# State-space slots: the output product behind the next tile's gate product, B and C projected as one block, the step projection in two parts, no drain between chunks

## The chip, the core and the metric

The kernel runs on one core of a Trainium2 chip. The metric is device time of one execution in microseconds (us). TensorE (PE in the profile) does matrix products and transposes into eight PSUM banks; VectorE (DVE), ScalarE (ACT) and GpSimd (POOL) do the rest; each engine runs its own list of instructions in order, and semaphores order them against each other.

## The reference, cut to what matters

A two-layer metaformer on 8 images of 1024 tokens with 256 channels. Only its first part, two stacked state-space blocks, is touched:

```python
zxbcdt = einsum('blc,pc->blp', h, wi)            # 512 gate z, 512 x, 64 B, 64 C, 8 steps dt
dt  = softplus(zxbcdt[..., -8:] + dtb)
xBC = silu(depthwise_conv(xBC, cw, taps=4, causal) + cb)
# per token: state s (8 heads, 64 x 64)
s = s * exp(dt * -exp(a_log)) + (dt * x) outer B
y = s . C + d_skip * x
y = y * silu(z);  y = y * rsqrt(mean(y*y) + eps) * nw
h = einsum('bld,cd->blc', y, wo)                  # output product
```

After it come expert layers, row attention and a graph layer, which are as they were.

## The kernel before

`mamba_layers` runs the two blocks over all eight images at once. The sequence is cut into eight tiles of 128 tokens ("chunks" c). In a chunk there are four steps (j: layer 0 on images 0 to 3, layer 0 on images 4 to 7, then layer 1 on each), and a step has four slots (i: one image's tile each). So a chunk has 16 slots, the stage 128. While a step runs, the projections and convolutions of the step one ahead are spread over its four slots (`ahead`): the turned input in slot 0, the B/C block, the step projection dt and the first two x blocks in slot 1, the other two in slot 2, the last convolution in slot 3.

The order of the work is written out by hand: each engine's block is a loop `Fori(0, TPB)` over chunks, its body unrolled over the 16 slots. On TensorE a slot is: from_state (L295, the state's part, into bank INTER), turn_y of the slot before (L302, transposes of y into TURN) and at once its output product (L308, into MISC, once ScalarE has copied yT, L473), from_chunk (L317, eight heads, into INTRA), then prepare of the next slot: the gate product (L271, into GATE), transposes of x (L277, into TURN), B transposed and C times B (L283, L284, into MISC, once the output product there has been used), then span_of (L291, L292, into LO and HI), the slot's share of the next step, and to_state (L326). The B/C block is projected by 64-row products L248 into the two halves of a bank so that odd and even images lie on different partitions; its taps have their own tables cw_bc and cb_bc. project_dt (L239) writes into bank LO, which ScalarE must have emptied (span_ready).

ScalarE's slot: copy_yT, scale_h in layer 0 (L479: the output product times 1/rms becomes the next layer's input), the tanh of chunk 4 in slot 3 (L454), tanh_z, copy_x, square, spans (L499, L500), then take_in for the blocks that have been projected (L440 to L446) and, in slot 1, dt_logs (L458, L460). VectorE's slot: decay_inter (L749), convolutions and activations (L705, L714), residual in layer 1 (L757), new_state (L789), finish (L779, L782), gate_z (L722), times_dt (L730), weigh (L739, and mix L743, which from_chunk needs), then dt_in, dt_out and convolutions of the step ahead. GpSimd multiplies by the decay (rise L601), adds the skip path (L582) and carries the convolution's edge between tiles. x_act of block 4 (L714, slot 3) is what the first transposes L277 of the next step wait for.

At a chunk's end each engine drains: TensorE turns y of slot 15 and does its output product inside the loop body, and slot 0 begins without either.

Of the kernel before, what the change touches and what calls it, by code (L numbers as in the profile page):

```python
# [14 lines left out]
P = 128  # L15
# [86 lines left out]
def mamba_layers(nc, d, X, ident, mean_after, rstd_after):  # L102
# [3 lines left out]
    with ExitStack() as ctx:  # L106
# [11 lines left out]
        cw = sb("cw", [P, LAYERS, XM, TAPS])  # L118
        cb = sb("cb", [P, LAYERS, XM])
        cw_bc = sb("cw_bc", [P, LAYERS, 2, TAPS])  # L120
        cb_bc = sb("cb_bc", [P, LAYERS, 2])
# [56 lines left out]
        N_LOADED = 16 * (3 * LAYERS + 10)  # L178
# [9 lines left out]
        class At:  # L188

            def __init__(self, c, k):  # L190
                self.c, self.k = c, k
# [21 lines left out]
        def _(sp):  # L213
# [6 lines left out]
            for tile_, name in ((norm_w, "norm_w"), (cw, "conv_w"), (cb, "conv_b"), (cw_bc, "conv_w_bc"), (cb_bc, "conv_b_bc"),  # L220
                                (ident, "ident"), (upto, "upto"), (after, "after")):
                sp.dma_start(tile_[:], d[name]).then_inc(S["weights_loaded"], 16)
# [6 lines left out]
        def _(pe):  # L229
# [6 lines left out]
            def project_dt(a):  # L236
                for i in range(QUAD):
# [3 lines left out]
                mm.then_inc(S["dt_proj"], 1)  # L241

            def project_bc(a):
                to = INTER[:, :].rearrange("p (m j t) -> p m j t", m=2, j=2)
                for m, o in enumerate((OB, OC)):
                    for e in range(2):
                        for k in range(KC):
                            mm = nc.tensor.matmul(to[NST * e:NST * (e + 1), m, :, :], w_in[a.l][:, k, o:o + NST],  # L248
                                                  hT[a.q][:, k, e::2, :], start=(k == 0), stop=(k == KC - 1))
                mm.then_inc(S["chunk_proj"], 1)  # L250
# [15 lines left out]
            def prepare(a, begun=True):  # L266
# [5 lines left out]
                mm.then_inc(S["z_done"], 1)  # L272
                if a.i == 0:
# [24 lines left out]
            def turn_y(a):  # L298
# [4 lines left out]
                mm.then_inc(S["y_turned"], 1)  # L303
                pe.wait_ge(S["yT_ready"], a.slots())
# [36 lines left out]
            project_dt(first)  # L341
# [13 lines left out]
            with pe.Fori(0, TPB) as c:  # L355
                for k in range(SLOTS):
                    a = At(c, k)
                    ahead = At(c, k + QUAD)
                    to_come = a.next()
                    if k == 0:  # L360
                        pe.wait_ge(S["chunk_in"], a.chunks(CHUNKS - 1))
                    elif a.i == 0:
# [5 lines left out]
                    else:  # L368
                        pe.wait_ge(S["chunk_in"], ahead.chunks(4))
                    from_state(a)  # L370
# [13 lines left out]
                    prepare(to_come)  # L384
# [17 lines left out]
                    elif a.i == 1:  # L402
                        pe.wait_ge(S["span_ready"], a.slots(1))
                        project_dt(ahead)
                        inter_bank_free(a)
                        project_bc(ahead)
# [12 lines left out]
                last = At(c, SLOTS - 1)  # L419
                pe.wait_ge(S["x_copied"], last.slots(1))  # L420
                pe.wait_ge(S["xdt_ready"], last.slots(1))
                turn_y(last)

        @block.scalar
        def _(act):
# [6 lines left out]
            def take_in(a, o, of, begun=True):  # L432
# [8 lines left out]
                if o == 0:  # L441
                    for m in range(2):
                        ins = nc.scalar.activation(pre[u][:, 2 * m:2 * m + 2, :], of[:, m * C:(m + 1) * C].rearrange("p (i t) -> p i t", i=2), ACT.Identity,
                                                   scale=cw_bc[:, a.l, m, TAPS - 1:TAPS], bias=cb_bc[:, a.l, m:m + 1])
                else:
                    ins = nc.scalar.activation(pre[u][:, :, :], of[:, :].rearrange("p (i t) -> p i t", i=4), ACT.Identity,  # L446
                                               scale=cw[:, a.l, o - 1, TAPS - 1:TAPS], bias=cb[:, a.l, o - 1:o])
                ins.then_inc(S["chunk_in"], 1)
# [76 lines left out]
            with act.Fori(0, TPB) as c:  # L525
                for k in range(SLOTS):
# [3 lines left out]
                    if k > 0:  # L530
                        before = At(c, k - 1)
                        copy_yT(before)
                        if before.l == 0:
                            scale_h(before)
# [21 lines left out]
                copy_yT(At(c, SLOTS - 1))  # L556

        @block.gpsimd
        def _(pool):
# [71 lines left out]
            with pool.Fori(0, TPB) as c:  # L631
# [21 lines left out]
                out_root(1, c, c * 2 + 2)  # L653

        @block.vector
        def _(dve):
# [39 lines left out]
            def convolve(a, o):  # L696
# [3 lines left out]
                dve.sem_inc(passed["dve"], 1)  # L700
# [1548 lines left out]
```

## Time and profile before

| | us |
|---|---|
| median of 3 runs (lowest to highest) | 5427.41 (5413.66 to 5429.45) |
| the profiled execution | 5426.9 |
| its span, first to last instruction | 5425.1 |
| busy TensorE / VectorE / GpSimd / ScalarE in the span | 4265.3 / 3035.1 / 1914.3 / 1354.0 |
| state-space stage in the span | 64 to 2371 |

In a row of a timeline the first number is the start in us from the span's start, the second the length of the run of equal instructions; a bracket names how long the engine was idle before and what ended it. An fp32 product counts as two instructions. Ends of matmuls overlap the next group's start a little, so sums are taken from start to start.

### The profile page before, as it was taken

The numbers are of one execution on the slowest core, as the hardware profiler recorded it, in microseconds if no ns is written. First come the engines' busy times: TensorE is split into PE (matmuls) and PEld (weight loads), VectorE is DVE, ScalarE is ACT, GpSimd is POOL, SyncE is SP. The second block draws the span as 40 slices with busy tenths as digits, with TensorE's granted clock in tenths as the row PEclk, the third lists the DMA queues.
The fourth block names the chain that finished last, engine by engine and source line by source line (L and its number), as shares of the span: only waits on it lengthen the run. The fifth ranks groups of instructions, "written<-read, shape, count | busy, mean of one in ns | idle before, by whom it ended". The sixth has DMA issues, their size and how long they took to land. (4 is left out here: it accounts for less than half of the span.)

```text
span 5425.1 us, 54844 instructions
## 1 busy us (share of the span) xinstructions
PE 4265.3 (79%) x16769; PEld 2647.8 (49%) x16769; DVE 3035.1 (56%) x4685; ACT 1354.0 (25%) x2530; POOL 1914.3 (35%) x1646
## 2 busy tenths in 40 slices
PE   6888888888888888879997842210688849999999
PEld 3545554545545554536665532210344426666666
DVE  5555556565656555564454469999677752122112
ACT  3434333434343333322221210000000002222222
POOL 2444444444444444420000028862777720000000
PEclk9999899898899898989997765555788879999999
DMA  2000000000000000001110010001000110000000
GB/s 89 1 1 1 1 1 1 1 1 1 1 1 1 1 1 1 1 21 42 36 45 7 0 62 16 0 0 8 6 6 6 6 33 8 8 8 12 8 8 12
DMA packets 72922, 62.52 MB, mean 12 GB/s; under 512 B 32502, under 2 KB 66618, under 8 KB 72250
## 3 DMA queue, kind: packets, MB, share of 16 engines
q1 hardware_dynamic: 61370, 56.45, 3.5%
q0 software_dynamic: 11264, 2.91, 1.0%
q8 instruction: 98, 1.61, 0.1%
q14 instruction: 190, 1.56, 0.1%
HBM read 49.88 MB, written 9.44 MB: 11 GB/s over the span
## 5 line engine op out<-in xcount | busy, mean ns | idle before, releaser
L1885 PE MATMUL se_b<-se_spread,se_is_lane 128*128 128x512 f32 (+1 forms) x1056 | 466.2, 582 | 113.2 <-DVE se_spread L1808 113.2
L2173 DVE SCALAR_TENSOR_TENSOR m_z<-m_by,m_gate_in,m_z 128x256 f32<-128x256 f32 x256 | 123.8, 484 | 672.9 <-PE m_by L2085 672.9
L2076 PE MATMUL m_bh<-m_tokT,gs_w 128*128 128x512 f32 x1024 | 453.0, 595 | 0.0
L2085 PE MATMUL m_by<-gs_w,m_hid 128*128 128x256 f32 x2048 | 452.6, 379 | 0.0
L308 PE MATMUL bank<-w_out,yT 128*128 128x256 f32 x1024 | 324.4, 472 | 152.4 <-ACT yT L473 144.5
L586 POOL TENSOR_TENSOR x_skip<-x_tok,d_half 128x512 f32<-128x512 f32 x129 | 164.3, 1274 | 722.7 <-ACT x_tok L491 722.7
L2085 PEld LDWEIGHTS m_by<-gs_w,m_hid 128*128 128x128 f32 x2048 | 386.6, 190 | 65.3 <-issue 15.3
L1885 PEld LDWEIGHTS se_b<-se_spread,se_is_lane 128*128 128x128 f32 x1056 | 203.9, 207 | 307.0 <-issue 307.0
L705 DVE SCALAR_TENSOR_TENSOR pre<-raw,cw,pre 128x512 f32<-128x512 f32 x396 | 343.5, 875 | 12.2
L308 PEld LDWEIGHTS bank<-w_out,yT 128*128 128x128 f32 x1024 | 232.3, 238 | 220.8 <-issue 183.4
L2141 ACT ACTIVATE m_hid<-m_bh,gs_b 128x512 f32<-128x512 f32 x256 | 175.9, 687 | 508.6 <-PE m_bh L2076 508.6
L2076 PEld LDWEIGHTS m_bh<-m_tokT,gs_w 128*128 128x128 f32 x1024 | 193.8, 191 | 223.0 <-issue 220.4
L743 DVE TENSOR_TENSOR mix<-span,bank 128x1024 f32<-128x1024 f32 x129 | 157.5, 1221 | 235.0 <-ACT span L500 235.0
L317 PEld LDWEIGHTS bank<-x_dt,mix 128*128 128x128 f32 x2048 | 270.3, 205 | 21.8 <-issue 12.4
L271 PE MATMUL bank<-w_in,hT 128*128 128x512 f32 x516 | 271.3, 651 | 1.6 <-ACT pre L446 1.6
L317 PE MATMUL bank<-x_dt,mix 128*128 128x64 f32 x2048 | 263.7, 285 | 4.0 <-issue 4.0
L1580 PE MATMUL te_bt<-ident,te_tok 128*128 128x128 f32 x128 | 31.5, 427 | 287.6 <-POOL te_tok L1542 287.6
L1736 POOL DMA_INDIRECT se_src_row<-gs_src_rows,se_src_at x176 | 233.8, 1328 | 64.1 <-issue 58.8
L1808 DVE TENSOR_TENSOR se_spread<-se_msg,se_is_tile 128x1280 f32<-128x1280 f32 x176 | 254.0, 1483 | 2.7
L254 PE MATMUL bank<-hT,w_in 128*128 128x512 f32 x528 | 254.4, 626 | 0.0
L601 POOL TENSOR_TENSOR rise<-upto,a_tok 128x1024 f32<-128x1024 f32 x130 | 246.5, 1896 | 8.9 <-DVE a_tok L694 6.8
L582 POOL TENSOR_TENSOR x_skip<-x_skip,y 128x512 f32<-128x512 f32 x128 | 173.7, 1357 | 190.1 <-DVE y L749 189.2
(335 smaller groups left out, 8050.3 us busy)
## 6 DMA issues: line engine op xcount, KB each, us to landing
m_w<-in_W SPq DMA_DIRECT2D x32, 512.0 KB, 4.2
X<-in_x SPq DMA_DIRECT2D x8, 1024.0 KB, 11.7
out<-X SPq DMA_DIRECT2D x16, 512.0 KB
gs_edge<-in_edges SPq DMA_DIRECT2D x1, 4096.0 KB
te_b_word<-in_edges SPq DMA_DIRECT2D x1, 4096.0 KB, 21.5
gs_w<-in_W SPq DMA_DIRECT2D x8, 512.0 KB
se_src_row<-gs_src_rows,se_src_at POOLq DMA_INDIRECT x176
se_dst_row<-gs_dst_rows,se_dst_at POOLq DMA_INDIRECT x176
```

The costliest lines, as they stand in the source:

```text
L254: mm = nc.tensor.matmul(to[:, :], w_in[a.l][:, k, OX + m * P:OX + (m + 1) * P], hT[a.q][:, k, :, :].rearrange("p i t -> p (i t)"), start=( ...
L271: mm = nc.tensor.matmul(GATE[:, :], hT[a.q][:, k, a.i, :], w_in[a.l][:, k, 0:DIN], start=(k == 0), stop=(k == KC - 1))
L308: mm = nc.tensor.matmul(MISC[:, 0:C], yT[:, m, :], w_out[a.l][:, m, :], start=(m == 0), stop=(m == XM - 1))
L317: mm = nc.tensor.matmul(INTRA[:, h * HD:(h + 1) * HD], mix[:, h, :], x_dt[:, h, :], start=True, stop=True)
L601: nc.gpsimd.tensor_tensor(rise[:, :, :], upto[:, :].unsqueeze(1).broadcast_to([P, HEADS, P]), a_tok[a.q][:, a.i, :].unsqueeze(2).broadcast ...
L705: ins = nc.vector.scalar_tensor_tensor(out=pre[u][:, at, :], in0=raw[u][:, at, k:k + P], scalar=scalar, in1=pre[u][:, at, :], op0=ALU.mult ...
L1736: pool.indirect_dma_start(out=row[u][:, c, :], out_offset=None, in_=rows, in_offset=bass.IndirectOffsetOnAxis(ap=at[u][:, c:c + 1], axis=0 ...
L1808: nc.vector.tensor_tensor(spread[c % RING][:, :, :], msg[u][:, c, :].unsqueeze(1).broadcast_to([P, DST_TILES, GM]), is_tile[u][:, c, :].un ...
L1885: mm = nc.tensor.matmul(bank[i][:, 0:w], is_lane[u][:, c, :], row[:, o:o + w], start=False, stop=False, skip_group_check=True)
L2076: mm = nc.tensor.matmul(bank_h[g % 2][:, :], w1[:, e, k, m * P:(m + 1) * P], tokT[:, k, :], start=(k == 0), stop=(k == KC - 1))
L2085: mm = nc.tensor.matmul(bank_y[y % 4][:, :], hid[e % 2][:, m, i * P:(i + 1) * P], w2[:, e, m, :], start=(m == 0), stop=(m == FM - 1))
L2141: nc.scalar.activation(hid[e % 2][:, m, :], bank_h[g % 2][:, :], ACT.Gelu, bias=b1[:, e, m:m + 1]).then_inc(S["h_free"], 1)
```

## The change

On TensorE turn_y no longer holds the output product: it becomes `project_out`, called from prepare behind the gate product. turn_y itself stands first in a slot. The loop body is a function `chunk`; chunk 0 is written out once ahead of the loop and slot 0 of the later chunks takes the turn, the output product and the residual of the last slot of the chunk before, so that the drain stands once, behind the loop. project_bc is now one 128-row product pair like an x block; the rearranging is done by VectorE's activation, in four pieces of 64 partitions. The taps of B/C come from the common table. project_dt is done in halves, behind x block 0 and behind x block 1; ScalarE does dt_logs behind take_in(1), VectorE dt_in behind the first convolution. VectorE finishes y ahead of the residual, and out_norm stands behind mix.

```diff
-            def project_dt(a):
-                for i in range(QUAD):
+            def project_dt(a, e):
+                for i in (2 * e, 2 * e + 1):
...
             def project_bc(a):
-                to = INTER[:, :].rearrange("p (m j t) -> p m j t", m=2, j=2)
-                for m, o in enumerate((OB, OC)):
...
+                project_x(a, XM, INTER)
...
                 mm.then_inc(S["z_done"], 1)
+                if behind:
+                    project_out(behind)
...
                 mm.then_inc(S["y_turned"], 1)
+
+            def project_out(a):
                 pe.wait_ge(S["yT_ready"], a.slots())
...
+            def chunk(c, begun):
                 for k in range(SLOTS):
...
+                    if drain:
+                        pe.wait_ge(S["x_copied"], a.slots())
+                        pe.wait_ge(S["xdt_ready"], a.slots())
+                        turn_y(before)
...
                     from_state(a)
-                    if k > 0:
-                        pe.wait_ge(S["x_copied"], a.slots())
-                        pe.wait_ge(S["xdt_ready"], a.slots())
-                        turn_y(At(c, k - 1))
                     from_chunk(a)
...
-                    prepare(to_come)
+                    prepare(to_come, drain, before if drain else None)
...
                     elif a.i == 1:
-                        pe.wait_ge(S["span_ready"], a.slots(1))
-                        project_dt(ahead)
                         inter_bank_free(a)
                         project_bc(ahead)
                         gate_bank_free(a)
                         project_x(ahead, 0, GATE)
+                        pe.wait_ge(S["span_ready"], a.slots(1))
+                        project_dt(ahead, 0)
                         pe.wait_ge(S["chunk_in"], ahead.chunks(0))
                         project_x(ahead, 1, INTER)
+                        project_dt(ahead, 1)
...
-                last = At(c, SLOTS - 1)
-                pe.wait_ge(S["x_copied"], last.slots(1))
-                pe.wait_ge(S["xdt_ready"], last.slots(1))
-                turn_y(last)
+            chunk(0, False)
+            with pe.Fori(1, TPB) as c:
+                chunk(c, True)
...
                         take_in(ahead, 0, INTER)
+                        take_in(ahead, 1, GATE)
                         dt_logs(ahead)
-                        take_in(ahead, 1, GATE)
                         take_in(ahead, 2, INTER)
...
+                    for m in range(2):
+                        for e in range(2):
+                            of, to = (slice(NST * n, NST * (n + 1)) for n in (m, e))
+                            ins = nc.vector.scalar_tensor_tensor(out=bc_act[a.q][to, m, :, :], in0=tanh[0][of, e::2, :], scalar=1.0,
+                                                                 in1=pre[0][of, e::2, :], op0=ALU.add, op1=ALU.mult)
...
+                    finish(a)
+                    if k > 0 or begun:
                         if before.l == 1:
                             residual(before)
-                            if before.i == 3:
-                                out_norm(before)
                         if before.e == 1:
                             new_state(before)
-                    finish(a)
```

TensorE before, from the last span product of slot 1 into slot 2 (REGISTER_ALU is bookkeeping for waits):

```order
L292 MATMUL bank<-rise,after 128x512
L239 MATMUL bank<-w_in,hT 128x8 x8
L248 MATMUL bank<-hT,w_in 64x256 x8
L254 MATMUL bank<-hT,w_in 128x512 x2
L409 REGISTER_ALU
L254 MATMUL bank<-hT,w_in 128x512 x2
L326 MATMUL bank<-x_end,b_tok 64x512
L367 REGISTER_ALU
L295 MATMUL bank<-state_0,bc_act 128x512
L302 MATMUL bank<-ident,y 128x128 x4
L308 MATMUL bank<-w_out,yT 128x256 x4
L317 MATMUL bank<-x_dt,mix 128x64 x8
```

The same stretch of TensorE now (L290 was L292, L250 an x block or the B/C block, L240 the step projection, L300 the turn, L293 from_state, L308 still the output product):

```order
L290 MATMUL bank<-rise,after 128x512
L250 MATMUL bank<-hT,w_in 128x512 x4
L240 MATMUL bank<-w_in,hT 128x8 x4
L250 MATMUL bank<-hT,w_in 128x512 x2
L240 MATMUL bank<-w_in,hT 128x8 x4
L326 MATMUL bank<-x_end,b_tok 64x512
L300 MATMUL bank<-ident,y 128x128 x4
L293 MATMUL bank<-state_0,bc_act 128x512
L317 MATMUL bank<-x_dt,mix 128x64 x8
L267 MATMUL bank<-w_in,hT 128x512 x2
L308 MATMUL bank<-w_out,yT 128x256 x4
```

The step projection, once eight products ahead of the blocks, stands in two halves behind them; the turn stands ahead of from_state, and the output product behind from_chunk (L317) and the gate product (L267).

ScalarE before, slot 1 from the first take_in to the reload of the tanh table:

```order
L440 COPY raw<-bank 128x4x128
L443 ACTIVATE pre<-bank,cb_bc,cw_bc 128x256 x2
L458 ACTIVATE dt_exp<-dt_low 128x32
L460 ACT_TABLE_LOAD
L460 ACTIVATE dt_log<-dt_exp 128x32
L435 REGISTER_ALU
L440 COPY raw<-bank 128x4x128
L446 ACTIVATE pre<-bank,cb,cw 128x512
L435 REGISTER_ALU
L440 COPY raw<-bank 128x4x128
L446 ACTIVATE pre<-bank,cb,cw 128x512
L454 ACT_TABLE_LOAD
```

ScalarE now, the same stretch (L454 and L456 are take_in, L467 and L469 dt_logs, L463 the tanh of the blocks, L482 the copy of yT):

```order
L454 COPY raw<-bank 128x4x128
L456 ACTIVATE pre<-bank,cb,cw 128x512
L454 COPY raw<-bank 128x4x128
L456 ACTIVATE pre<-bank,cb,cw 128x512
L467 ACTIVATE dt_exp<-dt_low 128x32
L469 ACT_TABLE_LOAD
L469 ACTIVATE dt_log<-dt_exp 128x32
L454 COPY raw<-bank 128x4x128
L456 ACTIVATE pre<-bank,cb,cw 128x512
L463 ACT_TABLE_LOAD
L463 ACTIVATE tanh<-pre 128x512 x2
L482 COPY yT<-bank 128x512
```

The logarithm and its table load moved from behind the first take_in to behind the second, ahead of the third.

TensorE before, slot 3 up to the transposes of the next step's first tile and the B product:

```order
L295 MATMUL bank<-state_0,bc_act 128x512
L302 MATMUL bank<-ident,y 128x128 x4
L308 MATMUL bank<-w_out,yT 128x256 x4
L317 MATMUL bank<-x_dt,mix 128x64 x8
L383 REGISTER_ALU
L271 MATMUL bank<-w_in,hT 128x512 x2
L277 MATMUL bank<-ident,x_act 128x128 x4
L283 MATMUL bank<-ident,bc_act 128x128
L284 MATMUL bank<-bc_act 128x128
```

TensorE now, slot 3:

```order
L300 MATMUL bank<-ident,y 128x128 x4
L293 MATMUL bank<-state_0,bc_act 128x512
L317 MATMUL bank<-x_dt,mix 128x64 x8
L267 MATMUL bank<-w_in,hT 128x512 x2
L308 MATMUL bank<-w_out,yT 128x256 x4
L275 MATMUL bank<-ident,x_act 128x128 x4
L281 MATMUL bank<-ident,bc_act 128x128
L282 MATMUL bank<-bc_act 128x128
```

L308 moved from ahead of from_chunk to between the gate product and the transposes (L277, now L275).

## Rows read from the trace of the kernel before

**Rows 1.** state-space stage as window: length, busy PE PEld DVE ACT POOL, clock, DMA, GB/s

```profile
64.00:2371.00 2307.00, 1996.94 (x7938) 1178.28 (x7936) 1333.28 (x2352) 907.18 (x1826) 1017.14 (x1185) 0.90 0.00 1
```

**Rows 2.** costliest groups, the output product: busy, mean ns, idle before, releaser

```profile
L308 PE MATMUL bank<-w_out,yT 128*128 128x256 f32 x1024 | 324.4, 472 | 152.4 <-ACT yT L473 144.5
```

**Rows 3.** TensorE in order of time, slots 0 to 2: start, us, [idle <-releaser]

```profile
277.19 1.12 PE L295 MATMUL bank<-state,bc_act 64*128 64x512 f32 x2
...
290.04 1.12 PE L295 MATMUL bank<-state,bc_act 64*128 64x512 f32 x2 [0.27 <-ACT hT L429]
...
292.52 1.97 PE L308 MATMUL bank<-w_out,yT 128*128 128x256 f32 x8 [0.77 <-ACT yT L473]
...
299.84 1.02 PE L292 MATMUL bank<-rise,after 128*128 128x512 f32 x2
302.04 1.95 PE L239 MATMUL bank<-w_in,hT 128*128 128x8 f32 x16 [1.18 <-ACT span L500]
...
305.85 3.75 PE L254 MATMUL bank<-hT,w_in 128*128 128x512 f32 x8
309.53 1.07 PE L326 MATMUL bank<-x_end,b_tok 128*64 128x512 f32 x2
311.58 1.12 PE L295 MATMUL bank<-state,bc_act 64*128 64x512 f32 x2 [0.98 <-ACT pre L446]
...
314.61 1.97 PE L308 MATMUL bank<-w_out,yT 128*128 128x256 f32 x8 [1.31 <-ACT yT L473]
```

**Rows 4.** ScalarE in order of time, slot 1

```profile
307.44 0.23 ACT L458 ACTIVATE dt_exp<-dt_low 128x32 f32<-128x32 f32 x1
...
309.13 0.57 ACT L440 COPY raw<-bank 128x512 f32<-128x512 f32 x1
309.59 0.78 ACT L446 ACTIVATE pre<-bank,cb,cw 128x512 f32<-128x512 f32 x1
```

**Rows 5.** TensorE in order of time, end and return of a chunk

```profile
347.45 1.97 PE L308 MATMUL bank<-w_out,yT 128*128 128x256 f32 x8 [0.99 <-DVE mix L743]
351.44 1.12 PE L295 MATMUL bank<-state,bc_act 64*128 64x512 f32 x2 [2.03 <-issue]
...
354.78 1.11 PE L317 MATMUL bank<-x_dt,mix 128*128 128x64 f32 x4 [0.66 <-issue]
...
364.94 1.12 PE L295 MATMUL bank<-state,bc_act 64*128 64x512 f32 x2 [0.27 <-ACT hT L429]
```

**Rows 6.** VectorE in order of time, slots 1 and 2

```profile
307.75 2.71 DVE L705 SCALAR_TENSOR_TENSOR pre<-raw,cw_bc,pre 128x256 f32<-128x256 f32 x6 [3.21 <-ACT pre L443]
...
324.10 1.22 DVE L743 TENSOR_TENSOR mix<-span,bank 128x1024 f32<-128x1024 f32 x1 [1.48 <-ACT span L500]
325.23 1.59 DVE L714 SCALAR_TENSOR_TENSOR bc_act<-tanh,pre 128x512 f32<-128x512 f32 x1
326.74 0.68 DVE L714 SCALAR_TENSOR_TENSOR x_act<-tanh,pre 128x512 f32<-128x512 f32 x1
```

**Rows 7.** GpSimd in order of time, slot 2

```profile
324.38 1.90 POOL L601 TENSOR_TENSOR rise<-upto,a_tok 128x1024 f32<-128x1024 f32 x1
```

**Rows 8.** TensorE in order of time, slot 3

```profile
329.40 1.58 PE L295 MATMUL bank<-state,bc_act 64*128 64x512 f32 x2 [1.53 <-ACT pre L446]
...
333.68 3.48 PE L308 MATMUL bank<-w_out,yT 128*128 128x256 f32 x8 [1.65 <-ACT yT L473]
...
341.80 0.63 PE L277 MATMUL bank<-ident,x_act 128*128 128x128 f32 x4 [1.14 <-DVE x_act L714]
```

**Rows 9.** windows of slot 2 and of slot 3's start

```profile
311.60:329.40 17.80, 14.95 (x61) 8.69 (x61) 13.89 (x30) 8.05 (x14) 8.91 (x11) 1.00 0.00 1
329.40:333.00 3.60, 2.62 (x6) 1.00 (x6) 3.53 (x8) 1.66 (x6) 0.21 (x1) 0.57 0.00 0
```

**Rows 10.** ScalarE in order of time, a slot 3 of layer 0

```profile
1064.32 0.47 ACT L479 ACTIVATE h_in<-bank,r 128x256 f32<-128x256 f32 x1 [3.80 <-PE bank L308]
1064.97 0.63 ACT L454 ACTIVATE tanh<-pre 128x512 f32<-128x512 f32 x1 [0.18 <-ACT h_in L479]
```

More of the change, by code:

```diff
@@ L240, in project_dt @@
                                               start=(k == 0), stop=(k == KC - 1))
-                mm.then_inc(S["dt_proj"], 1)
+                if e == 1:
+                    mm.then_inc(S["dt_proj"], 1)
             def project_bc(a):
-                to = INTER[:, :].rearrange("p (m j t) -> p m j t", m=2, j=2)
-                for m, o in enumerate((OB, OC)):
[L246 to L250, printed above, removed]
+                project_x(a, XM, INTER)
             def project_x(a, m, to):
@@ L440, in take_in @@
                 nc.scalar.copy(raw[u][:, :, TAPS - 1:], of[:, :].rearrange("p (i t) -> p i t", i=4))
[L441 to L448, printed above, removed]
+                m = (o - 1) % CHUNKS
+                nc.scalar.activation(pre[u][:, :, :], of[:, :].rearrange("p (i t) -> p i t", i=4), ACT.Identity,
+                                     scale=cw[:, a.l, m, TAPS - 1:TAPS], bias=cb[:, a.l, m:m + 1]).then_inc(S["chunk_in"], 1)
             def tanh_chunk(a, o, begun=True):
@@ L524, in _, with chunk @@
             spans(first)
-            with act.Fori(0, TPB) as c:
+            def chunk(c, begun):
                 for k in range(SLOTS):
@@ L555, in _ @@
                         decay_factors(ahead)
-                copy_yT(At(c, SLOTS - 1))
+            chunk(0, False)
+            with act.Fori(1, TPB) as c:
+                chunk(c, True)
+            copy_yT(At(TPB, -1))
         @block.gpsimd
@@ L630, in _, with chunk @@
             to_end(first)
-            with pool.Fori(0, TPB) as c:
+            def chunk(c, begun):
                 for k in range(SLOTS):
@@ L652, in _ @@
                         out_root(0, c, a.c * 2 + 1)
-                out_root(1, c, c * 2 + 2)
+                    if k == 0 and begun:
+                        out_root(1, c - 1, c * 2)
+            chunk(0, False)
+            with pool.Fori(1, TPB) as c:
+                chunk(c, True)
+            out_root(1, TPB - 1, TPB * 2)
         @block.vector
@@ L829, in _, with chunk @@
             weigh(first)
-            with dve.Fori(0, TPB) as c:
+            def chunk(c, begun):
                 for k in range(SLOTS):
@@ L853, in _ @@
                     weigh(to_come)
-                    if a.i == 0:
-                        pass
-                    elif a.i == 1:
+                    if before.i == 3 and before.l == 1 and (k > 0 or begun):
+                        out_norm(before)
+                    if a.i == 1:
+                        convolve(ahead, 0)
                         dt_in(ahead)
-                        convolve(ahead, 0)
                         convolve(ahead, 1)
@@ L871, in _ @@
                             write_h(a.j - 2, (c + 1) & (TPB - 1), a.c * 2 + (a.j + 1))
-                last = At(c, SLOTS - 1)
-                residual(last)
-                out_norm(last)
-                new_state(last)
+            chunk(0, False)
+            with dve.Fori(1, TPB) as c:
+                chunk(c, True)
+            last = At(TPB, -1)
+            residual(last)
+            out_norm(last)
             dve.wait_ge(S["out_rstd_ready"], QUADS * TPB + 1)
```

73 lines of the change are left out of this document (40 added, 33 removed).

## The prediction

> **What bounds the kernel now.** I read first the busy times by stretch. The state-space stage, eight chunks of 16 slots, runs from 64 to 2371 us [rows 1]; what follows are later stages that the change does not touch. In its 2307 us TensorE is busy for 1997 at a mean granted clock of 0.90; VectorE (1333), GpSimd (1017) and ScalarE (907) are far below. So TensorE's order, its waits and its clock set the time. I take the chunk as its four steps of four slots (a.i = 0 to 3; the j-th step prepares the next one): 2307/8 = 288.4 us, less 6.3 us that the chunk's end costs (worked out below), over 4: a step takes 70.5 us.
>
> Then the groups by cost: the output product L308 waits 144.5 us in all for ScalarE's copy yT [rows 2]. That is the wait the change goes for. Then TensorE in order of time, through slots 0 to 2 of one step [rows 3]: the row at 277.19 is the start of slot 0 (from_state), 290.04 slot 1, 311.58 slot 2. The reader is to see the waits in brackets: 0.77 and 1.31 before L308, 1.18 before the step projection L239 (until ScalarE has emptied its bank), 0.98 before slot 2 (until chunk 2 has been taken in). Slot 2 ran wholly at the upper level, 2.4 GHz (1.00). Slot 3 is different: after its waits of 1.53 and 1.65 the clock is 0.57 of full, mostly 1.2 GHz [rows 9], L308 takes 3.48 instead of 1.97, and the transposes L277 still wait 1.14 us for VectorE's last x_act [rows 8]. From the end of mix in slot 2 (324.10 + 1.22 = 325.32) to that row (341.80), VectorE's chain sets the pace, 16.5 us, with slower TensorE work beside it [rows 6, 8].
>
> **The change, slot by slot.** Times are start to start on TensorE, without a clock loss, which is added after.
>
> Slot 0. The wait of 0.77 goes, since from_chunk and the gate product stand between the turned y and L308, and so does the 0.27 before slot 1 [rows 3], behind turn_y's 0.65 us (311.58 to 314.61 less the 1.31 of waiting and L295's 1.1). A new wait comes: prepare asks for out_used right after L308 and four transposes. On ScalarE (layer 0) the scaling of that product takes 0.47 us and a follower starts 0.18 later [rows 10]; with the same hop ahead of and behind it this is 0.47 + 2 x 0.18 + 0.2 = 1.0, less some 0.4 of transposes: 0.6. VectorE's residual in layer 1 has as long a row ahead of it; I take 0.6 there too. 12.85 - 0.77 - 0.27 + 0.6 = 12.4 us.
>
> Slot 1. To the last span matmul: 299.84 - 290.04 = 9.80, less 0.77, less turn_y's 0.65 (it now stands at the slot's end), plus 0.6: 9.0. From there the B/C block is one product of L254's kind, 1.84 us ((309.53 - 305.85)/2), and the order is block, x0, half of the step projection (1.95/2), x1, the other half: 1.0 + 3 x 1.84 + 1.95 = 8.5, and pipelined 8.4. The wait of 1.18 is hidden. But ScalarE now does the step's exponential and logarithm behind the second half and ahead of take_in(2): some 0.5 for two small VectorE instructions (an estimate by the 0.23 of the exponential on the same tile, and hops), 1.69 from exp to the next copy, 1.24 for take_in [rows 4]: chunk 2 is in at 8.4 + 0.5 + 1.7 + 1.2 = 11.8. TensorE stands ready after to_state and turn_y at 8.4 + 1.07 + 0.65 = 10.1. It waits 1.7 us where it waited 0.98. Slot 1: 20.8, against 21.54 in these rows.
>
> Slot 2 to the end of mix: 13.74 before; less 1.31, less 0.65, plus 0.6: 12.4. The activation of the B/C block, one instruction before, becomes four on 64 partitions. Before, it ran 1.59 us instead of x_act's 0.68, since it could end only 0.5 after GpSimd's rise (324.38 + 1.90 = 326.28) [rows 6, 7]. Four pieces at 0.45 (2.71 us for six of 256 columns) after that end make 328.1 instead of 326.82: 1.25 later, for take_in(3) and for everything behind on VectorE. The bounds: 0.4 if the pieces begin under rise, and 3.85 if each of them is held up by 0.9 as the whole was; 1.25 is nearest to the row. The Trainium skill, "SBUF — State Buffer", section "Who interferes with whom", says that a VectorE instruction with two SBUF inputs and a GpSimd instruction that reads SBUF exclude each other for the whole instruction; the row agrees (0.5 us left after rise). By that rule the hold-up is paid once, by stretching in proportion (1.59/0.68) four pieces would take 4.2 us, 1.3 later still.
>
> End of mix to the transposes of slot 3. Layer 1: VectorE's chain as before plus 1.25: 16.5 + 1.25 = 17.7. Layer 0 has a shorter chain (no residual, no write_h), but another one comes in: ScalarE's tanh of chunk 4 stands behind scale_h [rows 10], and scale_h now waits for an output product that is issued after the gate product. Chunk 4 is in 328.1 - 325.3 + 2 x 1.24 = 5.3 after mix; from_state, from_chunk, gate and output need 6.5 more at full clock; with the clock loss of 3.2 that slot 3 shows already, 15.0; scale_h 0.47, tanh 0.6, VectorE's x_act 0.68 and four hops of 0.15 to 0.18 make 17.4.
>
> From these transposes to the next from_state: 347.45 - 0.99 - 341.80 = 4.65 [rows 5, 8], turn_y within.
>
> The clock. At the chunk's end TensorE waits 2.03 us and then runs from_state, from_chunk and gate: 13.50 us to the next slot (351.44 to 364.94), where an undisturbed slot without turn_y and output takes 12.85 - 0.77 - 1.80 (L308's 1.97 less its overlap with the next group) - 0.65 = 9.63, and 0.66 more goes on a stop within L317 [rows 5]: 3.2 us lost. The wait at slot 2, 1.7 us behind 1 us of tiny step matmuls, is followed by the same three; I put nine in ten on the fall there, 2.9 us. Ahead of slot 3's transposes TensorE now idles some 2 us (before: 1.14); what follows are the span's wide matmuls, so I put one in four on it: 0.8.
>
> The chunk's end. Before: 341.80 to 364.94 is 23.1, against 4.0 (4.65 less turn_y) + 12.85 elsewhere: 6.3 us. After, the 2.03 of the loop's return, the 0.66 and the 3.2 are still there, since every engine still returns; only the wait of 0.99 for mix is sure to go. 0.4 saved, seven times: 3 us. VectorE's and GpSimd's returns lie behind the gate and output products. Weights and constants come in fewer DMAs before 64 us; nothing waits for them in the loop: zero, one us either way. out_norm moved behind mix is some 0.7 us on an engine that waits there: zero.
>
> The sum. Layer 0: 12.4 + 20.8 + 12.4 + 2.9 + 17.4 + 4.65 + 0.8 = 71.35. Layer 1: 71.65. Mean 71.5 against 70.5: +1.0 a step, 32 steps, +32; less 3: +29. The profiled execution took 5426.9 us (span 5425.1), within 0.5 of the median of the runs, 5427.4. Forecast: **5456 us**. What the hidden copy wins (some 4.5 us of waits a step, with the old falls of the clock) goes back in three longer waits a step, each with the clock behind it.
>
> **Rivals.**
> One, faster: the clock holds at slot 2, because that wait is shorter than the 2.03 us at the loop. For it: before, waits of 0.98 and 1.31 around the same place left these rows at full clock [rows 3, 9]. Against it: slot 3's fall came after 1.53 and 1.65 [rows 8]. It gives 32 x 2.9 = 93 less: 5363. If slot 3 holds too, layer 0 gains 2.0 on 16 steps: 5331. The point that decides is a wait short enough that the rows after it stay at 1.00.
> Two, no change: the fall lasts only half as long, so half of the 2.9 is paid: 5456 - 46 = 5410; with the new out_used wait larger by 0.2 in each slot (128 x 0.2 = 26) it is 5436.
> Three, clearly slower: the four pieces are held up one by one, 2.6 more a step, or the clock falls ahead of every span in slot 3 (2.4 more a step): 5456 + 80 = 5536. For it speaks that rise is there in each slot 2; against, that the row shows one hold-up.
> That the copy's wait does not go at all I don't hold for likely: 3.5 us of matmuls now stand ahead of L308, and yT's copy takes 0.6.
>
> **How the numbers follow.** The forecast's mechanism 45 in 100, rival one 30, two 15, three 10. About 0.3% (16 us) is what can be told from no change. Of the forecast nine tenths are slower by more; rival one is faster; of two a third is faster by that much, the rest the same: that is 0.405 + 0.10 slower, 0.30 + 0.05 faster, the rest the same: faster 0.35, same 0.15, slower 0.50. The range goes from rival one, 5362, to between the forecast and rival three, 5520; the forecast's own is 5430 to 5495 (the bounds of the clock's two shares and of 0.4 on the activation).
>
> **What would show it.** Right: no idle time on TensorE ahead of L308 for yT; ahead of slot 2's from_state 1.5 to 2 us until ScalarE's pre, with rows near 0.5 to 0.6 of the clock behind; four pieces of bc_act that end 1.8 after rise; in slot 3 of layer 0 the transposes wait over 2 us for x_act, the tanh of chunk 4 waiting behind h_in. Wrong: slot 2 at clock 1.00 throughout, or a slot 1 much below 20.8, or a chunk's end without a stop of 2 us.

## The result and the profile after

The changed kernel takes 5521.73 us (median of 4 runs, 5514.57 to 5526.08), the kernel before 5428.43 beside it: a ratio of 1.0177, 95% interval 1.0156 to 1.0198. The forecast was 5456, its range ended at 5520. The direction was right, the size was not: 93 us slower where 29 were forecast. The profiled execution took 5520.1 us (span 5518.3), so the ledger below goes by 5520.1 - 5426.9 = 93.2.

The state-space stage as a window of the changed kernel (columns as in [rows 1]):

```profile
64.00:2465.00 2401.00, 2137.51 (x7558) 1249.88 (x7557) 1371.84 (x2358) 911.26 (x1794) 1017.09 (x1186) 0.85 0.00 1
```

All 94 us lie here (2307 before); the later stages take 3053 us in this trace, 3054 before. TensorE is idle for 47 us less (263.5 against 310.1), but busy for 141 us more with fewer instructions, and its granted clock fell from 0.90 to 0.85. Between the first and the last from_state of the stage the clock stood at 1.2 GHz for 710 us in 94 falls; before it was 434 us in 69. So the first thing to read is at which instructions the clock is low.

The costliest groups of the changed kernel (busy, mean ns | idle before, releaser), against [rows 2]:

```profile
L293 PE MATMUL bank<-state,bc_act 64*128 64x512 f32 x256 | 184.1, 808 | 137.3 <-ACT pre L456 137.3
L308 PE MATMUL bank<-w_out,yT 128*128 128x256 f32 x1024 | 260.9, 401 | 0.8 <-ACT yT L482 0.8
L275 PE MATMUL bank<-ident,x_act 128*128 128x128 f32 x516 | 92.7, 310 | 77.4 <-DVE x_act L739 77.4
```

The wait for yT, which the change goes for, went from 144.5 us to 0.8. Almost as much now stands ahead of from_state, L293: 137.3 us, all of it until ScalarE has taken in a projected block (71.4 before), and 77.4 ahead of the transposes L275, until VectorE's last x_act (26.3 before).

TensorE in order of time, from a slot 3 (its from_state is the row at 1004.29) to the next step's slot 2 (1058.27), layer 0:

```profile
1004.29 2.04 PE L293 MATMUL bank<-state,bc_act 64*128 64x512 f32 x2 [2.30 <-ACT pre L456]
1006.26 3.67 PE L317 MATMUL bank<-x_dt,mix 128*128 128x64 f32 x16
1009.72 3.73 PE L267 MATMUL bank<-w_in,hT 128*128 128x512 f32 x4
1013.24 2.50 PE L308 MATMUL bank<-w_out,yT 128*128 128x256 f32 x8
1018.04 1.08 PE L275 MATMUL bank<-ident,x_act 128*128 128x128 f32 x4 [2.30 <-DVE x_act L739]
...
1025.77 1.12 PE L293 MATMUL bank<-state,bc_act 64*128 64x512 f32 x2
1026.83 2.00 PE L317 MATMUL bank<-x_dt,mix 128*128 128x64 f32 x16
...
1058.27 1.49 PE L293 MATMUL bank<-state,bc_act 64*128 64x512 f32 x2 [1.97 <-ACT pre L456]
1059.70 3.67 PE L317 MATMUL bank<-x_dt,mix 128*128 128x64 f32 x16
1063.16 3.18 PE L267 MATMUL bank<-w_in,hT 128*128 128x512 f32 x4
```

The reader is to see three brackets of about 2 us in a step, and that from_chunk, L317, takes 3.67 behind two of them and 2.00 in slot 0. The granted clock (third column from the right) in windows over the same stretch:

```profile
1004.20:1014.00 9.80, 9.71 (x24) 6.08 (x25) 9.36 (x12) 2.20 (x6) 3.42 (x3) 0.50 0.00 0
1017.60:1024.80 7.20, 6.76 (x13) 2.89 (x13) 1.81 (x4) 2.52 (x7) 3.82 (x5) 0.53 0.00 0
1025.77:1057.00 31.23, 29.79 (x130) 18.02 (x129) 15.10 (x25) 13.12 (x27) 14.80 (x19) 1.00 0.00 1
1058.20:1065.70 7.50, 7.43 (x21) 4.88 (x22) 2.68 (x4) 2.85 (x4) 1.46 (x2) 0.54 0.01 2
```

Three falls to 1.2 GHz, one behind each bracket; between them the engine is at 2.4 GHz.

Adding the lengths of the 16 slots of a chunk (from_state to from_state; after: the chunks that repeat, from the third on; before: means over the first seven chunks):

| us in a chunk | before | after |
|---|---|---|
| four slots 0 | 52.5 | 48.8 |
| four slots 1 | 91.3 | 81.9 |
| four slots 2 | 72.7 | 84.0 |
| four slots 3, the chunk's end among them | 71.7 | 85.7 |
| the chunk | 288.2 | 300.4 |

Slots 0 and 1 gained 13.1, slots 2 and 3 gave 25.3 back. One more thing stands out: from the third chunk on every chunk takes 300.4 us, each slot agreeing with the same slot of the chunk before to some 0.03 us. The first chunk, still irregular, took 286.1: 71.5 a step.

### The profile page after: what moved, and what is told of

It reads as the page before. It is cut to its first block and busy times, and to the rows that moved or that the text cites. A ratio compares the mean times of both kernels' runs of the same rounds, so it can differ in the third digit from the quotient of the medians.

```text
span 5518.3 us, 53952 instructions
## 1 busy us (share of the span) xinstructions
PE 4411.0 (80%) x16373; PEld 2721.7 (49%) x16373; DVE 3072.5 (56%) x4684; ACT 1358.0 (25%) x2497; POOL 1910.7 (35%) x1646
## 5 line engine op out<-in xcount | busy, mean ns | idle before, releaser
L724 DVE SCALAR_TENSOR_TENSOR pre<-raw,cw,pre 128x512 f32<-128x512 f32 x495 | 418.7, 852 | 46.8 <-POOL raw L580 21.8
L2113 PEld LDWEIGHTS m_by<-gs_w,m_hid 128*128 128x128 f32 x2048 | 386.6, 190 | 65.3 <-issue 15.3
L317 PEld LDWEIGHTS bank<-x_dt,mix 128*128 128x128 f32 x2048 | 335.9, 257 | 135.3 <-issue 135.3
L317 PE MATMUL bank<-x_dt,mix 128*128 128x64 f32 x2048 | 356.7, 347 | 1.4 <-issue 1.4
L267 PE MATMUL bank<-w_in,hT 128*128 128x512 f32 x516 | 345.3, 806 | 2.6 <-ACT pre L456 2.6
L250 PE MATMUL bank<-hT,w_in 128*128 128x512 f32 x660 | 303.9, 600 | 0.0
L293 PE MATMUL bank<-state,bc_act 64*128 64x512 f32 x256 | 184.1, 808 | 137.3 <-ACT pre L456 137.3
L308 PEld LDWEIGHTS bank<-w_out,yT 128*128 128x128 f32 x1024 | 213.2, 208 | 107.0 <-issue 82.2
L308 PE MATMUL bank<-w_out,yT 128*128 128x256 f32 x1024 | 260.9, 401 | 0.8 <-ACT yT L482 0.8
```

Source lines behind the costliest of these rows:

```text
L250: mm = nc.tensor.matmul(to[:, :], w_in[a.l][:, k, OX + m * P:OX + (m + 1) * P], hT[a.q][:, k, :, :].rearrange("p i t -> p (i t)"), start=( ...
L267: mm = nc.tensor.matmul(GATE[:, :], hT[a.q][:, k, a.i, :], w_in[a.l][:, k, 0:DIN], start=(k == 0), stop=(k == KC - 1))
L293: nc.tensor.matmul(INTER[:, :], bc_act[a.q][a.rows, 1, a.pair, :], state[a.l][a.q][a.rows, a.pair, :], start=True, stop=True)\
L308: mm = nc.tensor.matmul(MISC[:, 0:C], yT[:, m, :], w_out[a.l][:, m, :], start=(m == 0), stop=(m == XM - 1))
L317: mm = nc.tensor.matmul(INTRA[:, h * HD:(h + 1) * HD], mix[:, h, :], x_dt[:, h, :], start=True, stop=True)
L724: nc.vector.scalar_tensor_tensor(out=pre[u][:, :, :], in0=raw[u][:, :, k:k + P], scalar=cw[:, a.l, m, k:k + 1], in1=pre[u][:, :, :], op0=A ...
```

## The experiments

Two theories at first. **Clock**: the three falls behind the waits are the loss. **Order**: the longer chains on ScalarE and VectorE are the loss, and the low clock only stretches work that would have waited anyway. Every ratio is to the kernel before, run beside it; "after" is the changed kernel, 5522.

**The step projection whole again**, right behind the B/C block, with the logarithms ahead of the second take_in and dt_in ahead of the convolutions:

```diff
+                        project_dt(ahead, 0)
+                        project_dt(ahead, 1)
                         gate_bank_free(a)
                         project_x(ahead, 0, GATE)
-                        project_dt(ahead, 0)
                         pe.wait_ge(S["chunk_in"], ahead.chunks(0))
                         project_x(ahead, 1, INTER)
-                        project_dt(ahead, 1)
...
+                        dt_logs(ahead)
                         take_in(ahead, 1, GATE)
-                        dt_logs(ahead)
```

> The changed kernel with the step projection in one piece again, behind the B/C block and ahead of both x blocks, and ScalarE's exponential and logarithm ahead of take_in(1) as before the change. Clock theory (the cost of the change is three waits a step and, mostly, the fall of TensorE's clock behind each): the wait of 1.97 us ahead of slot 2's from_state goes, and with it the fall behind it, about 3 us; slot 1 20.4 -> about 19.1, slot 2 21.0 -> about 18; 32 x 4.2 = 134 less than 5522: 5388, 5350 to 5430. Order theory (only the waits themselves cost, the clock does not matter): 32 x 1.3 = 42 less: 5480. If neither the split nor its place matters: 5522.

5281.13 us, ratio 0.973 (0.9714 to 0.9746): 240 below after, more than either theory gave. ScalarE's logarithm, TensorE's from_state of slot 2 and slot 2 as a window:

```profile
1164.85 0.23 ACT L469 ACTIVATE dt_log<-dt_exp 128x32 f32<-128x32 f32 x1
```
```profile
1167.98 1.09 PE L293 MATMUL bank<-state,bc_act 64*128 64x512 f32 x2
```
```profile
1167.90:1185.60 17.70, 15.02 (x61) 8.71 (x60) 11.83 (x22) 8.54 (x15) 7.49 (x10) 0.99 0.00 1
```

No bracket, no fall: in layer 0 slot 1 is 18.5 instead of 20.4 and slot 2 17.7 instead of 21.0; in layer 1 slot 2 is 18.2 to 18.4. Over the stage slots 1 and 2 are 150 us shorter, near the 134 that the clock theory gave. Another 91 came from slots 3, which this edit does not touch: they took 15.07 to 21.6 instead of the 21.3 to 21.6 of every step from the third chunk on.

**B and C projected and rearranged as before**, one activation instead of four pieces:

```diff
-                project_x(a, XM, INTER)
+                for m, o in enumerate((OB, OC)):
+                    for e in range(2):
+                        for k in range(KC):
+                            mm = nc.tensor.matmul(to[NST * e:NST * (e + 1), m, :, :], ...)
```

> The changed kernel with B and C projected as before the change (64-row products into two halves of the bank, one activation, tables of their own). Activation theory: bc_act 2.9 -> 1.55 us, so the wait ahead of slot 3's from_state shrinks from 2.4 to about 1.1 and VectorE's chain to the last x_act by 1.3: 32 x 1.3 = 42 less, 5480. With the clock theory the fall at slot 3 may go or get shorter as well, 3 to 5 us more in layer 1: down to 5400. Rival: the four pieces cost nothing on the path, since slot 3 waits for the output product and ScalarE: 5515 to 5530.

5341.21, ratio 0.984 (0.9824 to 0.9857), below every value expected. Slot 2 of layer 0, without a fall, is 16.68 (17.71 with the four pieces, above): the pieces cost 1.03. Slot 1 is 20.8 instead of 20.4. That is 0.6 net a step, 20 us; the run gained 180. Again slots 2 (16.7 to 21.7) and 3 (15.1 to 20.1) came loose.

**The tanh of chunk 4 ahead of scale_h on ScalarE**:

```diff
+                    if a.i == 3:
+                        tanh_chunk(ahead, 4)
                     if k > 0 and before.l == 0:
                         scale_h(before)
-                    if a.i == 3:
-                        tanh_chunk(ahead, 4)
```

> The changed kernel with two ScalarE instructions of slot 3 swapped: the tanh of chunk 4 ahead of the scaling of the output product. Queue theory: in layer 0 the transposes of slot 3 no longer wait 2.3 us for x_act behind the output product, and the clock does not fall there: 16 x (2.3 + 3.1) = 86 less, 5436, and layer 1 stays at 75.1 us a step. Without the clock 16 x 2.3 = 37 less: 5485. Rival (VectorE's chain is as late anyway): 5522.

5373.63, ratio 0.9901 (0.9884 to 0.9917), where 5436 was expected with layer 1 unchanged. Slot 3 of layer 0 went from 21.5 to 14.8 and 16.4, and that of layer 1, where no instruction moved, from 21.3 to between 17.0 and 19.8.

**Work in the waits.** Products of ident with w_in that nobody reads: two ahead of slot 2's from_state, two ahead of slot 3's, three (layer 0) or four ahead of slot 3's transposes. The order and all dependences stay.

```diff
+            def fill(to, n):
+                for _ in range(n):
+                    nc.tensor.matmul(to[:, :], ident[:, :], w_in[0][:, 0, 0:512], start=True, stop=True)
```

> The changed kernel with products added that nobody reads (128x128 by 128x512 into a free bank): two ahead of slot 2's from_state wait, two ahead of slot 3's, three (layer 0) or four (layer 1) ahead of slot 3's wait for x_act. Clock theory: the waits stay or are filled, the clock holds at 2.4 GHz, a step falls from 75.1 to about 66.5: 32 x 8.6 = 275 less, 5247, 5190 to 5330, faster than the kernel before although TensorE does 7 us more work a step. Order theory: the added work just fills the waits or adds to them: 5522 to 5600.

5274.94, ratio 0.9716 (0.970 to 0.9733): 247 below after, by adding work. Slot 3 of layer 0 on TensorE, and slots 2 and 3 as windows:

```profile
1475.18 2.74 PE L289 MATMUL bank<-w_in,ident 128*128 128x512 f32 x6
1479.02 0.63 PE L277 MATMUL bank<-ident,x_act 128*128 128x128 f32 x4 [1.09 <-DVE x_act L749]
```
```profile
1451.10:1468.80 17.70, 16.66 (x64) 9.38 (x65) 10.76 (x16) 8.48 (x15) 7.48 (x10) 1.00 0.00 0
1468.80:1483.50 14.70, 13.58 (x53) 7.53 (x53) 11.55 (x17) 6.28 (x15) 6.49 (x8) 1.00 0.01 2
```

In layer 0 the same order that makes slots of 21.0 and 21.5 makes 17.7 and 14.8 at 2.4 GHz. (In layer 1 slots 3 still took 17.0 to 20.2.) The order theory, which gave 5522 or more here, falls: the falls behind the waits are the loss. The longer chains cost something by themselves too: with the side edits undone and fillers (below), slots 1 and 2 are another 71 us shorter over the stage at full clock.

**The output product back behind the turn**, the rest of the change kept:

```diff
                         turn_y(before)
+                        project_out(before)
...
-                    prepare(to_come, drain, before if drain else None)
+                    prepare(to_come, drain)
```

> The changed kernel with only the output product put back: right behind the turn of y, ahead of from_state, where it waits for ScalarE's copy yT. If hiding that copy is a gain that the other parts ate up, this is slower than the changed kernel: 128 slots x (0.77 to 1.3 of yT wait less 0.4 of out_used wait) = 50 to 115 more, 5570 to 5635. If the late output product feeds the loss (in layer 0 ScalarE's scaling of it blocks the tanh that VectorE's last x_act needs, which leaves TensorE idle 2.3 us ahead of slot 3's transposes), that idle time and its fall of the clock go on 16 steps, 16 x 5.4 = 86 less, against the yT wait: 5520 to 5550.

5753.49, ratio 1.0597 (1.058 to 1.0615). The groups of that run:

```profile
L308 PE MATMUL bank<-w_out,yT 128*128 128x256 f32 x1024 | 364.8, 518 | 426.6 <-ACT yT L483 401.0
```

The wait for yT is 401 us, steps take about 82, and the time is above both values expected. So the move of the output product is worth some 230 us in this company. That is not the price of the wait in the kernel before: with the turn at the slot's end TensorE comes to the output product earlier, and ahead of slot 2 it waits 4.90 us, since yT's copy on ScalarE (at 1083.83) stands there behind the logarithm, a table load and two tanh.

**The three side edits undone together**, the first three diffs above in one kernel:

> The three undone parts together: step projection whole behind the B/C block, B and C projected as before, the tanh of chunk 4 ahead of the scaling. The output product stays behind the gate product and the drain stays out. If their gains add, 240 + 180 + 148 = 568 less: 4954, which cannot be since the step would be 57 us; if each of them mainly took away falls of the clock that the others take away too, the sum is much less. By the waits: step 66.7 (as with the step projection whole) less 1.3 (activation) less 1 (tanh, layer 0 only, half): 64.4 a step, 32 x 2.3 = 74 less than 5281: 5207, 5170 to 5260.

5235.24, ratio 0.9642 (0.9625 to 0.9658): 286 below after, and 3.6% below the kernel before. What is left of the change here, above all the late output product and the chunk's end without a drain, is a gain; the three side edits turned it into a loss. One by one they gave 241, 181 and 148, together half of that sum: each took away a large part of the same falls. **With fillers** on top, one ahead of slot 3's from_state and four or six ahead of its transposes:

```diff
+                    elif a.i == 3:
+                        fill(LO, 1)
...
+                        fill(LO, 4 if behind.l == 0 else 6)
```

> The same three parts together, and products that nobody reads where TensorE still waits: one ahead of slot 3's from_state, four (layer 0) or six (layer 1) ahead of slot 3's transposes. Clock theory: no fall of the clock is left, steps of about 12.2 + 18.5 + 17 + 14.5 (layer 0) or 16.5 (layer 1) = 63.2; 32 x 63.2 and 3117 us outside the stage give 5140, 5110 to 5190. If the fillers only take the place of waits: the same as without them. If they run past the waits: slower than without them.

5182.48, ratio 0.9552 (0.9535 to 0.9569). No fall is left in the stage. In layer 1, slot 3 still took 16.9 to 18.1, waiting for VectorE.

**A third theory, lock**: falls and step length hold each other in place, so that the same three falls come in every step. Then a small shift should free it. One unread product, 0.86 us, ahead of the gate product of slot 0:

```diff
                         pe.wait_ge(S["z_gated"], a.slots())
+                        nc.tensor.matmul(GATE[:, :], ident[:, :], w_in[0][:, 0, 0:512], start=True, stop=True)
```

> The changed kernel with one product that nobody reads added in slot 0 of every step, ahead of the gate product, where TensorE waits for nothing and is at its upper clock: 0.9 us of work, 32 times. Order theory (a step is a sum of works and waits): 32 x 0.9 = 29 more than 5522: 5551. Lock theory (from the third chunk on every step of the changed kernel lasts 75.1 us to 0.05, since the falls of the clock and the step's length hold each other in place; the steps before that, and those of the three kernels that undid one part, vary and average 66 to 72): the added work either disappears in the lock, 5522 within 5, or breaks it, and then the kernel gets faster by up to 100: 5420 to 5500. Only 5551 speaks for the order theory.

5421.57, ratio 0.9994 (0.9985 to 1.0004): 100 us below after, with 27 us of work added. A slot 2 of it on TensorE, and as a window:

```profile
1885.51 1.09 PE L293 MATMUL bank<-state,bc_act 64*128 64x512 f32 x2 [1.97 <-ACT pre L457]
1886.53 2.00 PE L317 MATMUL bank<-x_dt,mix 128*128 128x64 f32 x16
```
```profile
1885.50:1903.10 17.60, 14.94 (x60) 8.69 (x60) 10.67 (x16) 8.46 (x15) 7.48 (x10) 1.00 0.00 1
```

The wait is the same 1.97 that has a fall behind it at 1058.27 above; here from_chunk takes 2.00 and the clock is 1.00. One step earlier in the same run the same instructions, at 1.00 up to the same wait, are followed by a fall:

```profile
1812.84 1.25 PE L293 MATMUL bank<-state,bc_act 64*128 64x512 f32 x2 [1.97 <-ACT pre L457]
1814.02 3.68 PE L317 MATMUL bank<-x_dt,mix 128*128 128x64 f32 x16
```

So neither the length of the wait nor the work just ahead of it decides alone.

**Controls.** Two products in place of one; one product in the kernel before; one product in the kernel with the side edits undone and fillers, where few falls are left:

```diff
                         pe.wait_ge(S["z_gated"], a.slots())
+                        nc.tensor.matmul(GATE[:, :], ident[:, :], w_in[0][:, 0, 0:512], start=True, stop=True)
+                        nc.tensor.matmul(GATE[:, :], ident[:, :], w_in[0][:, 0, 0:512], start=True, stop=True)
```

> The changed kernel with two unread products ahead of the gate product in slot 0 (1.7 us of work a step, twice the pad of before). Lock theory: the step is free of the lock as with one product, so about 5421 plus the work itself, 32 x 0.86 = 27: 5449, 5400 to 5490, still below 5522. If a longer step finds another lock, anything up to 5600, with all steps alike again in the trace. Order theory from 5522: 5577.

> The kernel before with the same one unread product ahead of slot 0's gate product. Its steps vary, so it is in no lock: the work should cost what it is, 32 x 0.86 = 27, 5456, 5440 to 5475. If a pad helps any kernel (by keeping the clock up), it is below 5428.

> The version with the three parts undone and fillers, plus the same one unread product ahead of slot 0's gate product. Its steps have no fall of the clock to move, so the work costs what it is: 5182 + 27 = 5210, 5195 to 5220. If the pad helps here too, the gain of 100 it brought to the changed kernel was not a matter of the lock.

The last took 5213.51, ratio 0.962 (0.9604 to 0.9636), 31 us above the same kernel without the product (37 by the ratios): there it costs about what it is, 27. The kernel before took 5417.29, ratio 0.9997 (0.9987 to 1.0006), not the 27 more that were expected: it stood at 1.2 GHz for 329 us of the stage instead of 434, and its slots settled into a pattern too (chunks of 286.6 to 287.0, where it had 286.5 to 291.2). So a product helps there as well, where the steps did not repeat. **Two** products in the changed kernel gave 5519.66, ratio 1.0179 (1.0161 to 1.0196), not the 5449 expected. Here the low clock took 588 us, against 710 without and 407 with one product: two helped less. Over the stage slots 0 are 66 us longer, 55 of that the products, and slots 2 and 3 are 57 shorter. In its chunk from 1854 on the slots 0 are together 9.5 longer than after's, the slots 3 together 9.1 shorter. Of the 9.5, 6.9 are the products; the rest is in the chunk's first slot (16.7, in other chunks 14.0 to 18.4), at whose start TensorE stops where after's has no stop:

```profile
1853.79 0.63 PE L300 MATMUL bank<-ident,y 128*128 128x128 f32 x4 [0.98 <-issue]
1854.35 1.12 PE L293 MATMUL bank<-state,bc_act 64*128 64x512 f32 x2
1855.40 0.66 PE L317 MATMUL bank<-x_dt,mix 128*128 128x64 f32 x4
1856.92 1.52 PE L317 MATMUL bank<-x_dt,mix 128*128 128x64 f32 x12 [0.86 <-issue]
```

So it is shown that the changed kernel's steps repeat exactly, and that a shift of 0.86 moves them to another pattern with less time at the low clock. That falls and step length hold each other in place is not shown, nor that any shift helps. Repeating is not slow in itself: with the three side edits undone the chunks repeat too, at 262.8. Which falls come at a given shift I can't say from these runs.

**A faster version.** The side edits undone, fillers as above but four ahead of every slot 3's transposes, and on VectorE in slot 3 the residual behind the last x_act and write_h at the slot's end:

```diff
-                        if before.l == 1:
+                        if before.l == 1 and a.i != 3:
                             residual(before)
...
                         activate(ahead, 4)
+                        if before.l == 1:
+                            residual(before)
```

> The version with the three parts undone and fillers, with two pieces of VectorE's layer-1 work taken out of the chain that ends at slot 3's last x_act: write_h (1.3 us) from slot 2 to the end of slot 3, and the residual (0.95 us) from ahead of that activation to behind it; four fillers there in both layers. If VectorE's chain sets slot 3 of layer 1 (16.9 us against 14.65 in layer 0), it falls by 2.2 on 16 steps: 36 less, 5146, 5130 to 5165. If TensorE or ScalarE take over as the bound: 5165 to 5185.

5163.57, ratio 0.9531 (0.9515 to 0.9548), 6.4% below after by the two ratios and within the range of the first case. Slots 3 of the first step of layer 1 are 14.66 now; those of the second take 14.7 to 16.9. TensorE and VectorE in a slot 3 of layer 1, and a chunk as a window:

```profile
1257.11 3.60 PE L297 MATMUL bank<-w_in,ident 128*128 128x512 f32 x8
1260.82 0.63 PE L285 MATMUL bank<-ident,x_act 128*128 128x128 f32 x4
```
```profile
1259.98 0.68 DVE L758 SCALAR_TENSOR_TENSOR x_act<-tanh,pre 128x512 f32<-128x512 f32 x1
1260.59 0.47 DVE L801 SCALAR_TENSOR_TENSOR X<-bank,r,X 128x256 f32 x1
```
```profile
1330.80:1586.30 255.50, 245.79 (x1033) 142.57 (x1032) 167.00 (x292) 114.63 (x228) 124.59 (x148) 0.99 0.00 1
```

x_act now runs ahead of the residual, the transposes follow the fillers without a bracket, and the clock of the chunk is 0.99.

## Why the prediction missed

**What held.** The yT wait is gone. The wait ahead of slot 2's from_state is 1.97 (1.7 forecast), and it comes from the logarithms: in the changed kernel the last take_in of slot 1 stands behind the table load and the logarithm,

```profile
1055.45 1.28 ACT L469 ACT_TABLE_LOAD   x1
1056.74 0.23 ACT L469 ACTIVATE dt_log<-dt_exp 128x32 f32<-128x32 f32 x1
...
1057.35 0.78 ACT L456 ACTIVATE pre<-bank,cb,cw 128x512 f32<-128x512 f32 x1
```

and the fall behind it came as put, in full in 28 of 32 steps, at 3.3 (21.0 less 17.7) for 3.2. The out_used wait is 0.37 in layer 0 and 0.56 in layer 1 (0.6 forecast), slot 1 is 20.4 to 20.6 (20.8), slot 2 to the end of mix 15.5 (12.4 + 2.9 = 15.3). The four pieces on VectorE end 1.57 behind GpSimd's rise, 998.14 + 1.90 = 1000.04:

```profile
998.14 1.90 POOL L615 TENSOR_TENSOR rise<-upto,a_tok 128x1024 f32<-128x1024 f32 x1
```
```profile
998.76 2.85 DVE L736 SCALAR_TENSOR_TENSOR bc_act<-tanh,pre 64x256 f32<-64x256 f32 x4
```

1.8 was forecast, and the edit's cost of 1.25 a step was 1.03. The first piece ends 0.27 behind rise and the other three take 0.43 each, so the hold-up is paid once, not by each piece. By the Trainium skill, "SBUF — State Buffer", section "Who interferes with whom", such a pair excludes each other; the trace agrees.

**The step that failed first: the clock ahead of the spans in slot 3.** "I put one in four on it: 0.8." It falls every time in the steps that repeat: from the transposes to the next from_state it is 1025.77 - 1018.04 = 7.73 us, not 4.65 + 0.8 = 5.45. That is 2.3 a step, some 74 us over 32 steps; the forecast was short by 65. The reason given for one in four, that wide matmuls follow, was no row of the profile. The mechanism was there as half of rival three, which set it at 2.4 a step and had one in ten.

**The second: the fall in slot 3, and what hangs on it.** The 3.2 taken over from the chunk's end is too little: from_state, from_chunk, gate and output take 1015.74 - 1004.29 = 11.45, where 6.5 are needed at full clock, so 4.9 are lost. By the chain that the prediction named for layer 0 this reaches the transposes; ScalarE there:

```profile
1015.89 0.47 ACT L488 ACTIVATE h_in<-bank,r 128x256 f32<-128x256 f32 x1 [7.43 <-PE bank L308]
1016.54 0.63 ACT L463 ACTIVATE tanh<-pre 128x512 f32<-128x512 f32 x1 [0.18 <-ACT h_in L488]
```

h_in waits 7.43 for the output product, the tanh waits behind it (the hop of 0.18 of [rows 10]), x_act behind the tanh, and the transposes come 19.2 to 19.3 after mix instead of 17.4. In layer 1 the prediction saw only a longer chain of VectorE's own work; the same wait was there on VectorE:

```profile
640.63 0.48 DVE L783 SCALAR_TENSOR_TENSOR X<-bank,r,X 128x256 f32 x1 [0.93 <-PE bank L308]
641.27 0.43 DVE L787 BATCH_NORM_STATS2 out_stats<-X 128x6 f32 x1
641.61 0.68 DVE L739 SCALAR_TENSOR_TENSOR x_act<-tanh,pre 128x512 f32<-128x512 f32 x1
```

The residual waits for the late output product ahead of x_act, and the transposes come 18.9 after mix instead of 17.7.

**The third, in the change's favour: the chunk's end.** 5.9 of 6.3 us were to remain, the stop of 2.03 at the loop's return [rows 5] among them. TensorE there now, and VectorE:

```profile
649.65 0.66 PE L300 MATMUL bank<-ident,y 128*128 128x128 f32 x4
650.24 1.12 PE L293 MATMUL bank<-state,bc_act 64*128 64x512 f32 x2
```
```profile
652.70 0.69 DVE L775 TENSOR_TENSOR y<-bank,factors 128x512 f32<-128x512 f32 x1 [2.06 <-issue]
```

TensorE has no stop, which the prediction had named as a sign of being wrong; VectorE has one. The first slot 0 of a chunk takes 12.31 against 12.12 elsewhere, so 0.2 remained and not 5.9: 5.7 more than forecast were gained, seven times, 40 us. The sentence that was wrong is "every engine still returns": it took for granted that the return costs TensorE the same whatever stands around it.

**The ledger.** Steps, without the chunk's end: 75.0 against 71.5. In layer 0 the terms are 2.3 + 1.9 + 0.2 (slot 2 to mix) - 0.3 (slot 0) - 0.4 (slot 1) = 3.7, in layer 1 2.4 + 1.2 + 0.3 - 0.2 - 0.3 = 3.4: 32 x 3.5 = 112. The first two chunks did not yet have all the falls: 14.3 + 1.6 = 16 less. Chunk ends: 40 less. 5456 + 112 - 16 - 40 = 5512; measured 5520.1, and 8 stay unexplained.

What lay under it: the forecast took each fall as a chance of its own, and added expectations. In this kernel every step is the same list of instructions, so a fall that comes in one step can come in all 32. The first chunk, in which falls came and went, took the 71.5 a step that the sum gave, in part by luck: its first slot alone is 2.5 longer than in later chunks.

## What to carry to other kernels

A mean over chances is no forecast for a loop whose iterations can settle into the same falls of the clock every time: work out the time with the fall in every iteration and in none, and let the range hold both. Before an edit that hides one wait goes in, look at which waits it opens behind it on TensorE; when moving a dependent product later, follow all its readers (here scale_h on ScalarE and the residual on VectorE) to the next thing TensorE waits for. Unread products in a wait of some 2 us tell in one run whether the order or the clock is the loss, and may be worth keeping.

## What the runs showed of the hardware

- Adding 27 us of useless products made the changed kernel 100 us faster, adding twice that made it as slow as it had been (5421.57 and 5519.66 against 5521.73), and adding it once where no fall was left in the stage cost 31 us.
- Slot 2 of layer 0 took about 17.7, 19.3, 21.0 or 22.6 us in the changed kernel and with one product, with the same instructions: a fall cost it 1.6, 3.3 or 4.9 us.
- A wait of 1.97 us with the same instructions around it was followed by 1.2 GHz in one step and by 2.4 GHz in the next one of the same run. What tells the two apart stays open.
- The loop's return stopped TensorE for 2.03 and 0.66 us before, not at all after, and for 0.98 and 0.86 us with two products added; what decides it was not tested.
